# A projection bank for each item of the preparation, and convolutions spread over five levels of a turn

## The edit

The preparation gives each projection a bank of its own, out of 0, 1, 3, 5, 6 and 7, and runs in another order: token weights between k and q, decays' softplus ahead of the silus, sums behind them, and v's silu left out. Two series of products without a use (`WARM_SUMS`, `WARM_KEYS`) are added on TensorE. In a turn, VectorE's convolutions go over levels 0 to 4, those of q together in level 2, v0 in level 3, v1 in level 4; v's silu runs in level 3 of the turn that uses v, and both squares in level 4, ahead of v1's lead.

```diff
--- before.py
+++ after.py
@@ -43,7 +43,7 @@
 
-WARM_START, WARM_TURNS, WARM_TAIL, WARM_ROUTER, WARM_SHORT = 10, 18, 5, 9, 4
+WARM_START, WARM_TURNS, WARM_TAIL, WARM_ROUTER, WARM_SHORT, WARM_SUMS, WARM_KEYS = 10, 18, 5, 9, 4, 20, 12
 
 PASS_CHUNKS = (tuple(range(CHUNKS)), (OUT,))
@@ -55,10 +55,10 @@
 
-SCHEDULE = [(["kt0", "g0"], ["g1"], ["k0"]), (["k1"], [], ["q0"]), (["q1"], [], ["v0"]), (["v1"], [], ["vt0"]),
-            (["vt1"], [], ["sk0", "sk1"]), (["sq0"], [], ["gt0"]), (["gt1"], [], ["dg0"])]
-
-LAST = [(["kt0"], [], []), (["gt0"], [], []), (["gt1"], [], []), (["vt0"], [], []), (["vt1"], [], []),
+SCHEDULE = [(["kt0", "g0"], ["g1"], ["k0"]), (["k1"], [], ["q0"]), ([], ["q1"], []), ([], ["v0"], ["vt0"]),
+            (["vt1"], ["v1"], ["sk0"]), ([], ["sk1", "sq0"], ["gt0"]), (["gt1"], [], ["dg0"])]
+
+LAST = [(["kt0"], [], []), (["gt0"], [], []), (["gt1"], [], []), ([], [], ["vt0"]), (["vt1"], [], []),
         ([], [], []), ([], [], [])]
 
 PREPARE = ["k0", "k1", "q0", "q1", "g0", "g1", "v0", "v1", "sk0", "sk1", "sq0", "dg0"]
@@ -84,6 +84,23 @@
 ITEM_FREED = {}
 for _item in ITEMS:
     ITEM_FREED[_item] = sum(n != "dg0" and n not in CONV_ITEMS for _, n in ITEMS[:ITEM_AT[_item] + 1])
+
+PREPARE_BANK = {"k0": 5, "k1": 6, "q0": 3, "q1": 7, "g0": 0, "g1": 1, "v0": 5, "v1": 6, "sk0": 0, "sk1": 1, "sq0": 3,
+                "dg0": 7}
+
+ITEM_BANK = {"kt0": 5, "g0": 6, "g1": 5, "k0": 6, "k1": 5, "q0": 6, "q1": 5, "v0": 6, "vt0": 5, "vt1": 5, "v1": 6,
+             "sk0": 5, "sk1": 6, "sq0": 5, "gt0": 6, "gt1": 5, "dg0": 6}
+
+BANK_OF, BANK_BEFORE, _last = {}, {}, {}
+for _n, _item in enumerate(ITEMS):
+    _bank = PREPARE_BANK[_item[1]] if _item[0] < 0 else ITEM_BANK[_item[1]]
+    BANK_OF[_item], BANK_BEFORE[_item] = _bank, _last.get(_bank)
+    _last[_bank] = _item
 
 def convolved(turn, name):
@@ -337,7 +354,7 @@
             "gu_full", "silu_done", "h_made", "da_full", "daw_made", "out_full", "out_acc",
             "ffn_over", "attn_over", "stored",
             "beta_full", "beta_exp", "beta_made", "xf_full", "xf_ev",
-            "head_in", "head_g_in", "gate_w_in", "gate_made", "out_w_in0", "out_w_in1", "pj_full", "pj_free", "conv_lead", "conv_tap", "silu_head", "sq_head", "g_step",
+            "head_in", "head_g_in", "gate_w_in", "gate_made", "out_w_in0", "out_w_in1", "pj_full", "pj_free", "conv_lead", "conv_tap", "silu_head", "silu_v", "sq_head", "g_step",
             "ea_made", "na_made", "sp_made", "ge_made", "rn_made", "qk_made",
             "kr_set", "kr_made", "kr_scaled", "packed", "kq_back", "vw_set", "near_set", "aq_set", "beta_next", "beta2_made", "paired", "lvl_upd", "tot_made",
             "al_full", "bt_made", "masked", "p_full", "p_ev", "d_full", "vw_upd0", "vw_upd1",
@@ -379,19 +396,19 @@
             return pb[BX if i == PASS_STEPS[q] - 1 else BO]
 
         def item_bank(turn, name):
-            return pb[PJ[ITEM_AT[turn, name] % 2]]
+            return pb[BANK_OF[turn, name]]
 
         def bank_free(eng, turn, name):
 
-            n = ITEM_AT[turn, name]
-            if n >= 2:
-                before = ITEMS[n - 2]
-                if before[1] == "dg0":
-                    eng.wait_ge(S["aq_set"], before[0] + 2)
-                elif before[1] in CONV_ITEMS:
-                    eng.wait_ge(S["conv_tap"], CONV_TAPS * (convolved(*before) + 1))
-                else:
-                    eng.wait_ge(S["pj_free"], ITEM_FREED[before])
+            before = BANK_BEFORE[turn, name]
+            if before is None:
+                return
+            if before[1] == "dg0":
+                eng.wait_ge(S["aq_set"], before[0] + 2)
+            elif before[1] in CONV_ITEMS:
+                eng.wait_ge(S["conv_tap"], CONV_TAPS * (convolved(*before) + 1))
+            else:
+                eng.wait_ge(S["pj_free"], ITEM_FREED[before])
 
         block = ctx.enter_context(nc.Block())
 
@@ -457,7 +474,7 @@
             sp.wait_ge(S["kr_set"], 2 * NQ)
             sp.wait_ge(S["packed"], lv(NQ - 1, 0, 1) + 1)
             sp.wait_ge(S["aq_set"], NQ)
-            sp.wait_ge(S["silu_head"], 3 * NQ)
+            sp.wait_ge(S["silu_v"], NQ)
             for f in range(EARLY):
                 weights(1, f)
 
@@ -737,6 +754,8 @@
                     width = HC if kind == "q" else T
                     seqs = bank[:, 0:2 * width].rearrange("p (h t) -> p h t", h=2)
                     act.wait_ge(S["small_in"], SMALL_IN)
+                    if kind == "v" and turn >= 0:
+                        act.wait_ge(S["silu_v"], turn + 1)
                     for h in heads:
                         last = nc.scalar.activation(
                             acc[z][:, h, :], seqs[:, h - 2 * hh, width - acc[z].shape[2]:width], ACT.Copy,
@@ -808,7 +827,7 @@
 
                     target, of = [v.rearrange("p (h c t) -> p c h t", c=CHUNKS, t=P) for v in (target, flat2(acc[z]))]
                     nc.scalar.activation(target[:, 0], of[:, 0], ACT.Silu)
-                    nc.scalar.activation(target[:, OUT], backward(of[:, OUT]), ACT.Silu).then_inc(S["silu_head"], 1)
+                    nc.scalar.activation(target[:, OUT], backward(of[:, OUT]), ACT.Silu).then_inc(S["silu_v"], 1)
                     return
                 nc.scalar.activation(target, flat2(acc[z]), ACT.Silu).then_inc(S["silu_head"], 1)
 
@@ -819,7 +838,7 @@
                 nc.scalar.activation(gt, gt, ACT.Silu).then_inc(S["gate_made"], 1)
 
             def square(hp, z):
-                act.wait_ge(S["silu_head"], 3 * hp + z + 1)
+                act.wait_ge(S["silu_head"], 2 * hp + z + 1)
                 nc.scalar.activation(flat2(acc[z]), kqs[z], ACT.Square).then_inc(S["sq_head"], 1)
 
             def softplus(turn, step):
@@ -849,29 +868,23 @@
                                          scale=nega[:, 1, h:h + 1]).then_inc(S["ge_made"], 1)
 
             def prepare():
-                for name in ("k0", "k1", "q0", "q1"):
+                for name in ("k0", "k1"):
                     evacuate(-1, name)
                 token_weights()
+                for name in ("q0", "q1", "g0", "g1"):
+                    evacuate(-1, name)
+                for step in range(3):
+                    softplus(-1, step)
+                for name in ("v0", "v1"):
+                    evacuate(-1, name)
                 act.preload_act_table_set("silu_and_others")
-                evacuate(-1, "g0")
-                silu(0, 0, kqs[0])
-                for name in ("g1", "v0"):
+                for z in range(2):
+                    silu(0, z, kqs[z])
+                act.preload_act_table_set("natural_log_exp_and_others")
+                decays(-1)
+                for name in ("sk0", "sk1", "sq0"):
                     evacuate(-1, name)
-                silu(0, 1, kqs[1])
-                act.preload_act_table_set("natural_log_exp_and_others")
-                for name in ("v1", "sk0"):
-                    evacuate(-1, name)
-                softplus(-1, 0)
-                evacuate(-1, "sk1")
-                for step in (1, 2):
-                    softplus(-1, step)
-                evacuate(-1, "sq0")
-                decays(-1)
                 keys(0)
-
-                act.preload_act_table_set("silu_and_others")
-                silu(0, 2, vs)
-                act.preload_act_table_set("natural_log_exp_and_others")
 
             def turn(q):
                 prep = q + 1 < NQ
@@ -886,29 +899,33 @@
                         pack(q, l + 1, 1)
                     if l == 0 and q >= 1:
                         tail(q - 1, l)
-                    for name in before + between:
+                    if l == 3:
+                        act.preload_act_table_set("silu_and_others")
+                        silu(q, 2, vs)
+                    for name in before:
                         evacuate(q, name)
-                    if prep and l in (1, 2):
-                        softplus(q, l)
+                    if l == 4:
+                        if prep:
+                            for z in range(2):
+                                square(hp, z)
+                        if q >= 1:
+                            silu_gate(q - 1)
+                        act.preload_act_table_set("natural_log_exp_and_others")
+                    for name in between:
+                        evacuate(q, name)
+                    if prep and l == 1:
+                        softplus(q, 0)
+                        softplus(q, 1)
+                    if prep and l == 2:
+                        softplus(q, 2)
+                    if prep and l == 3:
+                        for z in range(2):
+                            silu(hp, z, kqs[z])
                     if q == NQ - 1 and l == 4:
 
                         act.wait_ge(S["pj_full"], ITEM_AT[NQ - 2, "v1"] + 1)
                         for i in range(2):
                             split_routes(1, i)
-                    if l == 3:
-                        act.preload_act_table_set("silu_and_others")
```

(47 more changed lines are left out.)

## What the kernel has to compute

```python
x = x + 0.5 * ffn(layernorm(x))          # experts of low rank, softmax router, top 6 of 64
x = x + attn(layernorm(x))
x = x + 0.5 * ffn(layernorm(x))

def attn(x):                             # 4 x 256 tokens, D = 256, 16 heads of 128
    q, k, v = (silu(conv4(x @ W)) for W in (Wq, Wk, Wv))     # causal, 4 taps
    q, k = l2norm(q), l2norm(k)
    beta = sigmoid(x @ Wb)
    g = -exp(A_log) * softplus(x @ Wf1 @ Wf2 + dt_bias)      # a decay for each key channel
    for t in tokens:                     # gated delta rule
        S = S * exp(g[t])
        S = S + outer(k[t], (v[t] - k[t] @ S) * beta[t])
        o[t] = q[t] @ S / sqrt(128)
    return (rmsnorm(o) * o_norm_w * silu(x @ Wg + bg)) @ Wo
```

## The kernel as it stood

| | us |
|---|---|
| time, median of 3 (lowest, highest) | 409.78 (408.54, 410.66) |
| the profiled execution's own time | 410.57 |
| its span, slowest core | 408.7 |
| spans of the 8 cores | 400.8 to 408.7 |
| busy in the span: PE, DVE, ACT, POOL | 354.0, 249.7, 187.5, 155.8 |
| first projection to the first `dg0` | 104.14 to 137.84 |

### Profiler output for the unedited kernel

One profiled execution on the slowest core, in us unless ns is written; L12 is line 12 of the kernel. 1 busy time (PEld: TensorE's weight loads), 2 busy tenths in 40 slices (PEclk: granted clock), 3 DMA queues, 4 the chain that ended last, 5 costly groups with the idle time before them and its releaser, 6 DMA issues.

```text
span 408.7 us, 6386 instructions; the slowest of 8 cores (400.8 to 408.7 us)
## 1 busy us (share of the span) xinstructions
PE 354.0 (87%) x2141; PEld 303.4 (74%) x2141; DVE 249.7 (61%) x696; ACT 187.5 (46%) x391; POOL 155.8 (38%) x286
## 2 busy tenths in 40 slices
PE   6878999999685497789988999889988999989996
PEld 5766887877461487668887698877878877879984
DVE  4454445424556678958799487995876653454532
ACT  2411121112266953794638947389633755232110
POOL 8401001000002295665947439664397660003000
PEclk9968999999997698999999999999999999999998
DMA  6999975000014010401104020000095060000000
GB/s 152 231 312 315 325 250 166 2 0 0 3 24 156 1 27 0 153 3 52 27 0 156 2 86 19 0 2 1 8 318 218 2 187 2 1 2 2 0 2 13
DMA packets 13679, 32.87 MB, mean 80 GB/s; under 512 B 3408, under 2 KB 7248, under 8 KB 12112
## 3 DMA queue, kind: packets, MB, share of 16 engines
q1 hardware_dynamic: 13648, 32.47, 25.8%
HBM read 32.34 MB, written 0.13 MB: 79 GB/s over the span
## 4 chain that ended last, share of the span: by engine, by line
PE 57%; DVE 19%; ACT 8%; DMA 5%; issue 5%; SPq 3%; POOL 2%; ACTq 0%; POOLq 0%; DVEq 0%
DVE arena L1295 8%; PE pb L1502 7%; PE pb L1586 6%; DMA arena<-expert_w 5%; PE pb L1697 5%; PE pb L1614 5%; PE pb L1504 4%; PE pb L1525 3%; DVE arena L1245 3%; PE pb L1526 3%; PE pb L1513 2%; PE pb L1489 2%; PE pb L1512 2%; PE pb L1678 2%; PE pb L1708 2%
## 5 line engine op out<-in xcount | busy, mean ns | idle before, releaser
L571 POOL TENSOR_TENSOR arena<-arena 128x256 f32<-128x256 f32 x56 | 39.4, 724 | 67.5 <-ACT arena L801 38.3
L1295 DVE SCALAR_TENSOR_TENSOR arena<-pb,arena 128x255 f32<-128x255 f32 (+2 forms) x144 | 51.0, 426 | 9.6 <-ACT arena L741 9.6
L1586 PE MATMUL pb<-arena 128*128 128x192 f32 x224 | 47.9, 340 | 2.1 <-POOL arena L550 2.1
L1697 PE MATMUL pb<-xnT,arena 128*128 128x256 f32 (+1 forms) x192 | 39.7, 352 | 8.2 <-DVE arena L1295 7.8
L547 POOL TENSOR_TENSOR arena<-arena 128x256 f32<-128x256 f32 x56 | 38.9, 694 | 12.1 <-PE pb L1586 12.0
L1502 PE MATMUL pb<-arena 128*128 128x256 f32 (+1 forms) x192 | 40.9, 336 | 0.0
L1697 PEld LDWEIGHTS pb<-xnT,arena 128*128 128x128 f32 x192 | 31.6, 192 | 12.6 <-DVE arena L1295 9.1
L1586 PEld LDWEIGHTS pb<-arena 128*128 128x128 f32 x224 | 36.8, 195 | 3.9 <-POOL arena L550 3.4
L1614 PE MATMUL pb<-arena 128*128 128x128 f32 x192 | 33.3, 291 | 4.5 <-ACT arena L695 4.4
L741 ACT ACTIVATE arena<-pb,arena 128x256 f32<-128x256 f32 (+1 forms) x48 | 18.5, 437 | 37.2 <-PE pb L1697 37.2
L1614 PEld LDWEIGHTS pb<-arena 128*128 128x128 f32 x192 | 28.1, 195 | 9.9 <-ACT arena L695 9.3
(11 more groups left out here) (216 smaller groups left out, 760.4 us busy)
## 6 DMA issues: line engine op xcount, KB each, us to landing
arena<-expert_w SPq DMA_DIRECT2D x12, 1088.0 KB, 19.1
arena<-head_w SPq DMA_DIRECT2D x4, 1536.0 KB, 7.3
arena<-expert_scale SPq DMA_DIRECT2D x12, 320.0 KB, 14.5
arena<-gate_w SPq DMA_DIRECT2D x4, 514.0 KB, 4.5
arena<-out_w SPq DMA_DIRECT2D x4, 512.5 KB, 5.7
arena<-route_w SPq DMA_DIRECT2D x12, 144.0 KB, 9.0
arena<-head_w SPq DMA_DIRECT2D x4, 256.0 KB, 3.9
shw<-shared_gu SPq DMA_DIRECT2D x1, 704.0 KB, 7.8
```

Of the source, the lines that this page charges most:

```text
L571: nc.gpsimd.tensor_tensor(r2, r2, by.unsqueeze(3).broadcast_to([P, QH, nb, m]), ALU.mult).then_inc(S["kr_scaled"], 1)
L1295: V.scalar_tensor_tensor(out=whole, in0=shifted_in, scalar=small[:, hp, h, 4 * z + i:4 * z + i + 1], in1=whole, op0=ALU.mult, op1=ALU.add) ...
L1586: last = MM(bank[:, hh].rearrange("p z (n m) -> p z n m", m=m), krp[l % 2][:, h, :], later, start=True, stop=True)
L1697: last = MM(bank[:, (h - 2 * hh) * width:(h - 2 * hh + 1) * width], hw[:, h, c:c + P], xnT[:, kt, T - width:T], start=kt == 0, stop=kt == ...
```

## Measured

The kernel now needs 3.3% less time.

The changed kernel takes 397.43 us (395.25 to 398.0, median of 4 runs), the kernel before 410.22 us in the same comparison: ratio 0.9666, 95% interval 0.9587 to 0.9744.

The account below looks back on a forecast made before the run. It took the preparation as all on the path and PE, busy 48.05 of 52.5 us, as limiting a turn's gain to about 4.4 us. Sum: 409.8 - 6 - 4.5 = 399.3 us, range 394.5 to 404.5.

Parts of the forecast that it names:

- The preparation, predicted at 6 us less: From first projection to `dg0`, 33.7 us before: a bank per projection and earlier decays save 6 us, all on the path.
- the sum of the work behind the projections in the new order: Preparation: projections end near 112, decays about 125.5, norms about 130; copies of `keys` start about 129.5 to 130.5, not 136.57.
- ScalarE's queue alone: Preparation: ACT does evacuations, softplus, v's evacuations, table load, silus (1.7), another load, then the sums' Ln and Exp (3.7).
- The turns, predicted at 1.5 us each: The three turns that prepare a next turn: 1.5 us net saved in each, 4.5 us for three.
- standing three times behind convolutions: In a turn, PE waits three times behind convolutions of about 2.3 us; the new schedule takes most of these waits out.
- The feared late lead of v1: Level 4: v1's lead late on ACT, DVE idles, turns grow over 2 us each, about 413 us; chance of slower 0.06.
- The last turn: The turn that prepares no next one: gains little or nothing from v's later silu.

## Looking back

### Why the prediction was right, and where it was not

**The main cause is the banks of the preparation.** With only the table of free banks put into the kernel before (its twelve items on six banks in place of two), order and turns unchanged, the stretch from the first projection to GpSimd's first scaling of keys fell from 37.24 to 27.17 us; the full change has 27.35. This is 10 of the 13.6 us that the stages of the full change lost. With two banks, TensorE could not project q before VectorE had read k's bank to the end, and on the slowest core before, the chain that ended last passes three such places: the second q projection (at 111.86) behind k's convolutions, the second decay projection (L1702) behind those of q, the last sums (L1723) behind v's.

```profile
107.04 4.78 DVE arena L1295 x12
111.86 1.16 PE pb L1697 x8
...
114.66 3.02 DVE arena L1295 x12
117.72 1.13 PE pb L1702 x4
...
125.34 2.35 DVE arena L1295 x6
127.74 2.09 PE pb L1723 x2
```

With the bank table alone the sums end 16.4 us after the first projection, in place of 27.4. The page PSUM — Partial Sum Buffer of the Trainium skill, section Summary: rules for kernel authors, advises to target a different bank, or at least a different quadrant, when PSUM is read while a matmul runs. It is a rule against collisions, which no run here shows. What the runs show is the price of keeping to it on two banks by waiting: TensorE waited 1.67 us and once more 1.18 us for convolutions ahead of the q projections, and with more banks not at all.

**The preparation, predicted at 6 us less, had the right mechanism and was put too small.** Measured were 9.0 us to the first diagonal product (34.71 to 25.73, median core) and 9.9 us to GpSimd's scaling. The step that missed is the sum of the work behind the projections in the new order. It put the end of the decays at about 21.4 us after the first projection and the start of the copies of keys at 25.4 to 26.4 us, 6 to 7 us sooner than before, and took the 6; the decays ended after 20.5 us and the copies started after 24.45 us, 8.0 us sooner. Nor is ScalarE's queue alone the path there, as it had it: the chain that ended last goes from softplus through VectorE (L1322, v0's convolution, a square) to the sums. Rows of the changed kernel:

```profile
111.58 2.59 DVE arena L1322
114.17 2.34 DVE arena L1308 x6
116.52 1.14 DVE arena L1315
117.79 1.97 PE pb L1736 x4
```

Two more terms were left out. The core that it was read from had a short preparation (33.7 us to the diagonal product; three cores have that), while five cores had 34.7 to 36.7 us, with TensorE's clock low for 3.4 to 10.2 us early in it besides: 1.0 us on the median core. And the diagonal product took 1.13 us at the full clock in place of 2.05: 0.9 us. 8.0, 1.0 and 0.9 are the 9.9.

**The new order and the added products have no part in this once the banks are free.** The prediction built its 6 us on the new order too, and gave the products no term. Free banks in the old order, 27.17 us; free banks, new order and products, 27.35 us; new order without the products, 30.0 us. The new order puts silu and squares behind softplus, so TensorE stands 6.26 us ahead of the sums and its clock falls; the products hold the clock and win the 2.65 us back. On two banks order and products do pay, 5.0 us (37.24 to 32.20), but which part of either does it was not tried. The products in the old order on two banks paid nothing (410.85 us, ratio 1.0008): they held TensorE 4.6 us past the time at which the squares were ready.

**The turns, predicted at 1.5 us each, gained 1.5, 1.1 and 1.1 us.** The new turns with the old preparation showed the same stage times, and 404.96 us against 409.67. The prediction had TensorE standing three times behind convolutions; it waited for them twice in turn 1, 1.5 and 1.4 us, and as predicted both waits are gone. Part came back as waits for ScalarE's copies, which the second half of a product needs: 2.7 us against 1.1.

```profile
PE pb L1714 <- DVE arena L1295: 1.5, 1, 1.5
PE pb L1697 <- DVE arena L1295: 1.4, 1, 1.4
PE pb L1614 <- ACT arena L695: 1.1, 2, 0.9
```

```profile
PE pb L1627 <- ACT arena L712: 2.7, 4, 0.8
```

The first three rows are before, the last is after. Two of the four waits after, 0.68 us each, are the copy itself (0.6 us), begun as soon as the product before it was done, and TensorE stands idle meanwhile. In all, the waits listed for this turn went from 5.3 to 3.8 us. Which part of the turns' change (the convolutions' levels, v's later silu, the squares' place) brings the gain was not tried.

**The feared late lead of v1 cost nothing.** In turn 1 it ran from 211.02 to 211.86, behind the squares, the gate's silu and a table load as feared, but VectorE was busy until 212.4 and began the convolution without a wait. The last turn gained nothing, as predicted: 54.4 us in both.

**What I did not see are the falls of the clock that the old turns meet behind a shorter preparation.** With the new preparation and the old turns, seven of eight cores had the clock at 0.50 for 3.4 us in turn 1, on the core looked at right after TensorE had stood 1.53 us for v1's convolution, and such a turn took 54.3 us in place of 52.7. In the kernel before only one core had this, and with free banks in the old order four. With the new turns no core had it in turns 1 and 2, in any of four kernels. In totals this does not stand out from the scatter: the preparation alone gave 8.6 us, the new turns alone 4.7 us, and the whole change 12.8 us. Why the fall met one core before and seven with the new preparation is open: all eight cores of both kernels show the same two standstills, 1.4 and 1.5 us, in turn 1.

**The total, 397.4 us, lay within the range around 399.3 us.** The preparation missed by 3 to 4 us, the turns by 0.8 us the other way, so a part of the nearness is that the two misses have opposite signs.

### What to carry to other kernels

Where a stretch runs alone and its buffers go round in twos, look for the first wait of the producer for a bank: one such wait early shifts all that follows, and try spare banks if no other work uses them in that stretch. Try the banks by themselves before reordering the queues, since an order that was worth 5 us on two banks, together with added products, was worth nothing on six. In these runs, products without a use helped where TensorE would have stood still for 6.26 us (2.65 us won), and gained nothing ahead of work that was ready.

### What the runs showed of the hardware

- A standstill of TensorE of 1.53 us in a busy turn was followed by 3.4 us at the lower clock on some cores and by none on others, in the same kernel; the cost was about 1.65 us a fall. In turns 1 and 2 with the new schedule the longest standstill was 0.78 us, and none of the 32 cores of four kernels had a fall there. In turn 0 of the changed kernel the longest two are 1.7 and 1.04 us, and three of eight cores had a fall.
- The six products of the sums took 2.8 us at the full clock and 5.46 us at a granted clock of 0.50.
- A table load of ScalarE cost 1.28 us and nothing beside it: after the change the activation before it ends at 113.01, the load starts at 113.03, and the next activation starts at 114.32. The page ScalarE: Activation LUTs of the Trainium skill, section What ACT_TABLE_LOAD costs, gives about 1.28 us for the load, which agrees, and a drain that makes it about 2.66 us in all, which this trace doesn't show; the measurement decides.
